# A fused pre-norm attention gate and FFN: transposes on TensorE, single-bank similarities, written-out engine orders

## The diff under test

All keys and all `z2T` are transposed on TensorE, through one PSUM bank `ptr`, and copied out by VectorE or ScalarE; tables say which engine normalises and which copies for each slot and half. The similarities are split by half: three single banks in place of two double ones, one maximum per half. The LoRA transpose moves from `psm` to `psf`. The loops over slots become lists of calls, one list for each engine. For slot 15 the layer norm's mean and variance of `h` are worked out from sums taken earlier, the exponentials run on ScalarE, and `h`, `z2tok`, `z2T`, the base matmul, the last addition and the store are done in two halves of 512 columns.

```diff
+NORM = "DDDDDDDPADAAAAPAADAPPADPPDPPPAAD"
+EVAC = "DDDADADADADDDDDAAAADADDADADDAADA"
+ZEVAC = "AAAADAADDDDDADA"
...
-    cmax = sb("cmax", [128, NP, 4], F32)
+    cmax = sb("cmax", [128, NP, 8], F32)
...
-    psq = [ex.enter_context(nc.psum_tensor(f"psq{i}", [128, 2, 512], F32)) for i in range(2)]
+    psq = ex.enter_context(nc.psum_tensor("psq", [128, 3, 512], F32))
...
-    pst = [psb[:, i, :].bitcast(BF16).rearrange("p (c f) -> p c f", c=NCHUNK) for i in range(2)]
+    ptr = ex.enter_context(nc.psum_tensor("ptr", [128, NCHUNK, 128], BF16))
...
-        def key_transpose(p, s):
-            col, k = 2048 * s + 128 * p, 2 * (p % 2) + s
-            e.wait_ge(k_na, 2 * (p - NPE) + s + 1)
-            e.dma_start(kT[:, :, col:col + 128], ktok[:, k, :], transpose=True).then_inc(d_kt[k], 16)
-
-        def z_transpose(m):
-            e.wait_ge(f_z, m + 1)
-            if m >= 2:
-                e.wait_ge(f_out, m - 1)
-            e.dma_start(z2T[:, m % 2, :, :], z2tok[:, m % 2, :], transpose=True).then_inc(d_zt[m % 2], 16)
...
+        def normalise(p, s):                                  # GpSimd; VectorE and ScalarE have their own
+            e.wait_ge(k_inv, 2 * p + s + 1)
+            if p >= 2:
+                e.wait_ge(k_tr, 2 * (p - 2) + s + 1)
+            e.tensor_tensor(ktok[:, 2 * (p % 2) + s, :], gel(p, s), inv[:, p, s:s + 1].broadcast_to([128, D]),
+                            ALU.mult).then_inc(k_norm["P"], 1)
...
+        def take_bank(evacuated):                             # TensorE
+            if bank_user:
+                e.wait_ge(*bank_user[-1])
+            bank_user.append(evacuated)
...
         def key_transposes(p, s):
-            e.wait_ge(k_nd, 2 * p + s + 1)
+            e.wait_ge(*normed(p, s))
...
+            take_bank(keys_in(p, s))
             for c in range(NCHUNK):
-                mm = e.transpose(pst[s][:, c, :], ktok[:, 2 * (p % 2) + s, 128 * c:128 * c + 128], ident[:, :])
+                mm = e.transpose(ptr[:, c, :], ktok[:, 2 * (p % 2) + s, 128 * c:128 * c + 128], ident[:, :])
             mm.then_inc(k_tr, 1)
+        def z_transposes(m):
+            e.wait_ge(f_z, m + 1)
+            take_bank(z_in(m))
+            for c in range(NCHUNK):
+                mm = e.transpose(ptr[:, c, :], z2tok[:, m % 2, 128 * c:128 * c + 128], ident[:, :])
+            mm.then_inc(f_ztr, 1)
...
-            if n >= 2:
-                e.wait_ge(q_red, n - 1)
+            if n >= 3:
+                e.wait_ge(q_red, n - 2)
             for c in range(NCHUNK):
-                for s in range(2):
-                    mm = e.matmul(psq[n % 2][:, s, 0:w], kT[:, c, 128 * m:128 * m + 128],
-                                  kT[:, c, 2048 * s + 512 * i:2048 * s + 512 * i + w], start=(c == 0),
-                                  stop=(c == NCHUNK - 1 and not last), skip_group_check=True)
+                mm = e.matmul(psq[:, n % 3, 0:w], kT[:, c, 128 * m:128 * m + 128],
+                              kT[:, c, 2048 * s + 512 * i:2048 * s + 512 * i + w], start=(c == 0),
+                              stop=(c == NCHUNK - 1 and not last), skip_group_check=True)
...
-        for j in range(LAST):
-            if j < NPE:
-                key_transposes(j, 0)
-                key_transposes(j, 1)
-            if j < NP:
-                similarity_step(j, 0)
...
+        ema_square_sum(); key_transposes(0, 0); similarity(0, 0, 0); key_transposes(0, 1)
+        similarity(0, 0, 1); key_transposes(1, 0); similarity(1, 0, 0); key_transposes(1, 1)
+        key_transposes(2, 0); similarity(1, 0, 1); key_transposes(2, 1); similarity(2, 0, 0)
...
+        similarity(12, 1, 1); similarity(12, 2, 0); similarity(12, 2, 1); base(7); similarity(12, 3, 0)
+        lora_out(7); similarity(12, 3, 1); similarity(13, 0, 0); base(8); lora_gate(9); lora_out(8)
...
+        similarity(15, 3, 1); lora_gate(14); base(13); lora_out(13); base(14); gated_transpose(14)
+        z_half(0); z_half(1); lora_out(14); lora_gate(15); base_half(0); base_half(1)
+        gated_transpose(15); lora_half(0); lora_half(1)
...
-            out = smax[:, m:m + 1] if NSTEP[m] == 1 else cmax[:, m, i:i + 1]
-            e.tensor_reduce(out, psq[n % 2][:, :, 0:w], axis=AX.XY, op=ALU.max).then_inc(q_red, 1)
+            e.reduce_max(cmax[:, m, 2 * i + s:2 * i + s + 1], psq[:, n % 3, 0:w], axis=AX.X).then_inc(q_red, 1)
```

More of the change, by code:

```diff
@@ L37, in step_width, with turn @@
     return 512 if i < m // 4 else 128 * (m % 4 + 1)
-def dma_turns(p):
-    return sum(1 for q in range(NPE, p + 1) if q % 2 == p % 2)
+def turn(table, t):
+    return table[:t + 1].count(table[t])
 def build_program():
@@ L129, in build_program @@
     tgTb = sb("tgTb", [128, 2, 128], BF16)
-    psq = [ex.enter_context(nc.psum_tensor(f"psq{i}", [128, 2, 512], F32)) for i in range(2)]
+    lsg = sb("lsg", [128, 1], F32)
+    lmg = sb("lmg", [128, 1], F32)
+    lt = sb("lt", [128, 2], F32)
+    lvx = sb("lvx", [128, 1], F32)
+    lvg = sb("lvg", [128, 1], F32)
+    lxg = sb("lxg", [128, 1], F32)
+    lc = sb("lc", [128, 1], F32)
+    lc2 = sb("lc2", [128, 1], F32)
+    lq = sb("lq", [128, 1], F32)
+    psq = ex.enter_context(nc.psum_tensor("psq", [128, 3, 512], F32))
     psb = ex.enter_context(nc.psum_tensor("psb", [128, 2, 512], F32))
@@ L170, in base_bank, with normed, keys_in, z_in @@
     def base_bank(m):
-        return psq[0] if m == NP - 2 else psb
+        return psq[:, 0:2, :] if m == NP - 2 else psb[:, :, :]
+    def normed(p, s):
+        return k_norm[NORM[2 * p + s]], turn(NORM, 2 * p + s)
+    def keys_in(p, s):
+        return k_evac[EVAC[2 * p + s]], turn(EVAC, 2 * p + s)
+    def z_in(m):
+        return f_zev[ZEVAC[m]], turn(ZEVAC, m)
     def sp_program(e):
@@ L184, in load_other, with constants_in @@
                         xd[2048 + 128 * p:2048 + 128 * p + 128, :]).then_inc(d_xo[p % NXO], 16)
+        def constants_in():
+            e.dma_start(ident[:, :], idd).then_inc(d_id, 16)
+            e.dma_start(maskm[:, :], mmd).then_inc(d_mm, 16)
+            e.dma_start(masko[:, :], mod).then_inc(d_mo, 16)
+            e.dma_start(wm[:, :], wmd).then_inc(d_wm, 16)
         def store(m):
@@ L201, in sp_program, with store_half @@
[L201 to L217, removed]
+        def store_half(o):
+            e.wait_ge(t_add, o + 1)
+            e.dma_start(yd[128 * NP - 128:128 * NP, 512 * o:512 * o + 512],
+                        gm[:, NXM - 1, 512 * o:512 * o + 512]).then_inc(d_y[NXM - 1], 16)
@@ L241, in weights, with var1, rstd1, shift1 @@
             e.dma_start(vPb[:, :], vpd).then_inc(d_vp, 16)
-        def rstd(p):
+        def var1(p, s):
+            e.wait_ge(k_mv, 2 * p + s + 1)
+            e.tensor_tensor(ve[:, p, s:s + 1], mv[:, p, s, 1:2], ceps[:, 0:1], ALU.add).then_inc(k_ve, 1)
+        def rstd1(p, s):
+            e.wait_ge(k_ve, 2 * p + s + 1)
+            e.tensor_tensor(rs[:, p, s:s + 1], ve[:, p, s:s + 1], cmh[:, 0:1], ALU.pow).then_inc(k_rs, 1)
+        def shift1(p, s):
+            e.wait_ge(k_rs, 2 * p + s + 1)
+            e.tensor_scalar(nb[:, p, s:s + 1], mv[:, p, s, 0:1], rs[:, p, s:s + 1], -1.0,
+                            ALU.mult, ALU.mult).then_inc(k_nb, 1)
+        def floor1(p, s):
+            e.wait_ge(k_sq, 2 * p + s + 1)
+            e.tensor_scalar(sm[:, p, s:s + 1], ss[:, p, s:s + 1], 1e-24, None, ALU.max).then_inc(k_sm, 1)
+        def inverse1(p, s):
+            e.wait_ge(k_sm, 2 * p + s + 1)
+            e.tensor_tensor(inv[:, p, s:s + 1], sm[:, p, s:s + 1], cmh[:, 0:1], ALU.pow).then_inc(k_inv, 1)
+        def var(p):
             e.wait_ge(k_mv, 2 * p + 2)
             e.tensor_tensor(ve[:, p, :].unsqueeze(2), mv[:, p, :, 1:2], ceps[:, :].unsqueeze(2),
[L246 to L249, removed]
+                            ALU.add).then_inc(k_ve, 2)
+        def rstd(p):
+            e.wait_ge(k_ve, 2 * p + 2)
+            e.tensor_tensor(rs[:, p, :], ve[:, p, :], cmh[:, :], ALU.pow).then_inc(k_rs, 2)
+        def shift(p):
+            e.wait_ge(k_rs, 2 * p + 2)
             for s in range(2):
@@ new lines, in lines @@
+        def lines():
+            e.wait_ge(t_x, 1)
+            e.wait_ge(k_sq, 2 * NP - 1)
+            e.tensor_scalar(lmg[:, :], lsg[:, :], 1.0 / D, None, ALU.mult).then_inc(t_ln, 1)
+            e.wait_ge(t_ln, 1)
+            e.tensor_scalar(lt[:, 0:1], lmg[:, :], lmg[:, :], -1.0, ALU.mult, ALU.mult).then_inc(t_ln, 1)
+            e.tensor_scalar(lt[:, 1:2], lmg[:, :], mv[:, NP - 1, 0, 0:1], -1.0, ALU.mult, ALU.mult).then_inc(t_ln, 1)
+            e.tensor_tensor(lvx[:, :], mv[:, NP - 1, 0, 1:2], ceps[:, 0:1], ALU.add).then_inc(t_ln, 1)
+            e.wait_ge(t_ln, 3)
+            e.tensor_scalar(lvg[:, :], ss[:, NP - 1, 0:1], 1.0 / D, lt[:, 0:1], ALU.mult, ALU.add).then_inc(t_ln, 1)
+            e.tensor_scalar(lc[:, :], lxg[:, :], 1.0 / D, lt[:, 1:2], ALU.mult, ALU.add).then_inc(t_ln, 1)
+            e.wait_ge(t_ln, 6)
+            e.tensor_scalar(lc2[:, :], lc[:, :], 2.0, None, ALU.mult).then_inc(t_ln, 1)
```

(229 more changed lines are left out.)

333 lines of the change are left out of this document (193 added, 140 removed).

## The program it belongs to

```python
# x: (4, 4096, 1024) float32, layer norm without weights
def attn(x):                              # called on layernorm(x)
    out = gelu(x)                         # tanh form
    out_norm = out / norm(out)
    ema_sim = out_norm @ (ema / norm(ema))
    sim = out_norm @ out_norm.T           # per batch, 4096 x 4096
    seq_sim = max over s < t of sim[t, s] # row 0 takes ema_sim
    fam = w_seq * seq_sim + (1 - w_seq) * ema_sim
    gate = 1 - alpha + alpha * exp(-tau * fam)
    return out * gate[..., None]
def ffn(x):                               # called on layernorm(x)
    gate = softmax(x @ gate_w.T)          # 8 experts
    t = einsum('nh,erh->ner', x, lora_U)  # rank 16
    return x @ W.T + einsum('ne,eor,ner->no', gate, lora_V, t) / 16
h = x + attn(layernorm(x))
y = h + ffn(layernorm(h))
```

## Where the time went without the edit

| what | value |
|---|---|
| time, median of 3 runs | 265.02 us (264.0 to 265.87) |
| the profiled execution, its time and span | 264.64 us, 262.6 us |
| TensorE matmul busy | 212.8 us (81%), 1282 instructions |
| TensorE weight load busy | 110.3 us (42%) |
| VectorE busy | 182.4 us (69%), 380 instructions |
| ScalarE busy | 127.4 us (49%), 159 instructions |
| GpSimd busy | 94.7 us (36%), 189 instructions |
| chain that ended last | TensorE 57%, VectorE 18%, issue 8%, DMA 7%, GpSimd 5%, ScalarE 2% |

### Profiler output for the unedited kernel

How to read it: one execution, slowest core, us unless ns; L and a number is a source line. 1 busy time by engine, 2 the same in 40 slices (tenths; PEclk the granted TensorE clock), 3 DMA queues, 4 the chain that set the end, 5 groups by cost and what they waited for, 6 DMA issues and landing times.

```text
span 262.6 us, 4566 instructions; the slowest of 8 cores (260.2 to 262.6 us)
## 1 busy us (share of the span) xinstructions
PE 212.8 (81%) x1282; PEld 110.3 (42%) x1282; DVE 182.4 (69%) x380; ACT 127.4 (49%) x159; POOL 94.7 (36%) x189
## 2 busy tenths in 40 slices
PE   0006267397988989999999999999999999999492
PEld 0005243233454544445454544445445445444140
DVE  2558899277889888989888878684564745646431
ACT  2194765947678577765756565646153200200200
POOL 0383463334462725527071706234140120210320
PEclk9999995769999999999999999999999999999859
DMA  5899999989998998899955542706644040140321
GB/s 155 285 314 298 220 174 237 134 211 192 199 228 178 261 178 232 227 188 262 133 170 113 169 80 83 122 0 147 56 119 83 0 121 0 42 81 0 120 82 80
DMA packets 54376, 39.21 MB, mean 149 GB/s; under 512 B 47056, under 2 KB 47056, under 8 KB 54352
## 3 DMA queue, kind: packets, MB, share of 16 engines
q1 hardware_dynamic: 51264, 36.18, 59.7%
q0 software_dynamic: 2224, 2.64, 7.2%
q10 hardware_dynamic: 864, 0.11, 0.3%
HBM read 22.16 MB, written 8.39 MB: 116 GB/s over the span
## 4 chain that ended last, share of the span: by engine, by line
PE 57%; DVE 18%; issue 8%; DMA 7%; POOL 5%; ACT 2%; DVEq 1%; SPq 0%; POOLq 0%; ACTq 0%
PE psq L342 36%; PE psb L380 15%; DMA z2T<-z2tok 4%; DVE st L451 3%; DVE st L452 3%; DMA xo<-x 3%; DVE gm L499 2%; PE psb L395 2%; PE psf L364 2%; DVE cmax L460 2%; DVE hst L502 1%; DVE hst L503 1%; POOL lexp L277 1%; DVE gm L545 1%; ACT z2tok L660 1%
## 5 line engine op out<-in xcount | busy, mean ns | idle before, releaser
L342 PE MATMUL psq<-kT 128*128 128x512 bf16 (+3 forms) x640 | 129.8, 355 | 4.6 <-ACT kT L654 4.6
L342 PEld LDWEIGHTS psq<-kT 128*128 128x128 bf16 x640 | 53.5, 99 | 55.5 <-issue 8.9
L380 PE MATMUL psb<-wTb,z2T 128*128 128x512 bf16 x240 | 57.9, 397 | 1.9 <-DVE gm L545 1.9
L460 DVE TENSOR_REDUCE cmax<-psq 128x1 f32<-128x1024 f32 (+3 forms) x36 | 38.9, 1083 | 16.1 <-PE psq L342 9.6
L667 ACT ACTIVATE tgTb<-psm 128x128 bf16<-128x128 f32 x16 | 4.4, 272 | 69.5 <-PE psm L386 69.5
L380 PEld LDWEIGHTS psb<-wTb,z2T 128*128 128x128 bf16 x240 | 23.8, 102 | 30.6 <-issue 7.8
L277 POOL TENSOR_TENSOR lexp<-cE,lsub 128x8 f32<-128x8 f32 x16 | 26.4, 1651 | 21.9 <-DVE lsub L513 21.9
L650 ACT ACTIVATE ktok<-gm,inv 128x1024 bf16<-128x1024 f32 x13 | 14.9, 1148 | 30.3 <-POOL inv L258 30.3
L262 POOL TENSOR_TENSOR gx<-cE,gt 128x1 f32<-128x1 f32 x16 | 9.4, 590 | 44.0 <-DVE gt L486 44.0
L632 ACT ACTIVATE gm<-xm,nb,rs 128x1024 f32<-128x1024 f32 x16 | 19.6, 1227 | 9.9 <-POOL nb L251 9.9
L660 ACT ACTIVATE z2tok<-gm,hnb,hrs 128x1024 bf16<-128x1024 f32 x16 | 19.8, 1236 | 8.4 <-POOL hnb L270 8.4
(11 more groups left out here) (78 smaller groups left out, 232.9 us busy)
## 6 DMA issues: line engine op xcount, KB each, us to landing
xm<-x SPq DMA_DIRECT2D x16, 512.0 KB, 7.0
xo<-x SPq DMA_DIRECT2D x16, 512.0 KB, 6.4
y<-gm SPq DMA_DIRECT2D x16, 512.0 KB, 3.5
wTb<-wt POOLq DMA_DIRECT2D x1, 2048.0 KB, 35.7
kT<-ktok SPq DMA_TRANSPOSE x26, 3.3
ugb<-ug POOLq DMA_DIRECT2D x1, 272.0 KB, 20.7
vPb<-vp POOLq DMA_DIRECT2D x1, 256.0 KB, 36.2
z2T<-z2tok SPq DMA_TRANSPOSE x16, 4.7
```

The lines of the kernel that those rows point to most:

```text
L342: mm = e.matmul(psq[n % 2][:, s, 0:w], kT[:, c, 128 * m:128 * m + 128], kT[:, c, 2048 * s + 512 * i:2048 * s + 512 * i + w], start=(c == 0 ...
L380: e.matmul(ps[:, o, :], z2T[:, m % 2, c, :], wTb[:, c, 512 * o:512 * o + 512], start=(c == 0), stop=False, skip_group_check=True)
L460: e.tensor_reduce(out, psq[n % 2][:, :, 0:w], axis=AX.XY, op=ALU.max).then_inc(q_red, 1)
```

## On the chip

The edit saved 1.3% of the run time.

The changed kernel takes 261.75 us (median of 4 runs, 261.4 to 262.13) against 265.43 us for the kernel before on the same chip: a ratio of 0.9871, 95% interval 0.9828 to 0.9913. It is faster, by 3.7 us; 15 us were forecast. The profiled execution took 261.71 us, its slowest core's span is 260.2 us.

A forecast was written before the change was run, and what follows sets the result against it. The prediction took TensorE to set the end from about 100 us on, waiting for inputs before that. Sum: 265 + 22 (transposes) - 25 (early idle) - 5 (clock) - 7 (end) = 250 us, range 241 to 260.

The forecast's parts named there:

- Transposes cost 22 us of TensorE: All stages: 42 added groups of eight transposes at about 0.52 us each add 22 us to TensorE, the bounding engine.
- About 25 us of early idle time come back: Early span: keys per half slot, written-out orders and FFN work shifted later recover about 25 us of TensorE's idle time.
- about 40 us: Start of the kernel: the first 15 us plus later idle time and throttled clock cost TensorE about 40 us.
- VectorE's load fits, since it falls late: VectorE, whole span: about 27 us more work makes 209 us busy, which still fits because its load falls late.
- The clock gives about 5 us: TensorE's early stretches: a denser TensorE recovers about 5 us of throttled clock.
- The end saves about 7 us: End of the kernel: the transfer, the statistics and the halves of the last slot save about 7 us.
- The other side: VectorE's list and the single transpose bank delay early keys; idle time stays, ending near 278 us; chance of slower 0.12.

## Review

### Why the prediction was right in direction and wrong in size

The forecast was 250 us, with 241 to 260; measured were 261.75 us. **The main cause of the outcome: the early idle time of TensorE that was to pay for the transposes came back only in part (9.5 of 25 us), so everything up to the last similarity step lost 4.1 us, and the whole gain lies behind that step, 6.3 us.** Of these, 2.9 us hang on the treatment of the last slot: with slot 15 put back to whole tiles, and all else left changed, the kernel took 266.09 us against 265.98 us before, a ratio of 1.0001 (0.9979 to 1.0023). The 3.4 us that were still saved at the end and the loss before it about cancel there.

Point by point:

- *Transposes cost 22 us of TensorE.* Nearly right as work: a group of eight takes 0.445 us, 42 groups 18.7 us. As time it was too much: with seven of eight transposes left out the kernel took 255.84 us, 5.9 us less than with them (4.6 us by the ratios to the kernel before), where their work is 18 us. TensorE then idled 8.0 us between 50 and 160 us (2.4 us with them), beside a VectorE that is 94% busy.
- *About 25 us of early idle time come back.* **This is the step that failed.** TensorE's idle time in the first 100 us went from 39.2 to 29.7 us: 9.5 us. Of the "about 40 us" that the start costs, 24.8 us lay in the first 30 us, in which TensorE waits for the first keys, and 24.1 us of those are still there: a first key goes through load, statistics, gelu, norm and normalisation, and though its transposes start at 17.55 us in place of 20.1 us (medians of the cores), TensorE gained only 0.7 us by 30 us. Of the 14.4 us between 30 and 100 us 8.8 us came back. The forecast took most of the sum over all stages for recoverable without asking, stage by stage, what ended the wait.
- *What holds that start* is not settled. Taking 5.1 us of statistics from VectorE in the first four slots gave 262.24 us, and issuing the weights later on GpSimd 261.39 us: neither moves the end. Nor do the transposes hold it: with seven of eight transposes left out the first 512-column step starts at 42.7 us in place of 43.4 us. The trace shows the single waits (for the first normalised key 7.4 us, then some of 1 to 3 us behind each copy or normalisation), so a chain of latencies is likely, but no run shortened it, and the cause stays open.
- *VectorE's load fits, since it falls late.* Wrong in place. Its 197.1 us are less than the 209 forecast, but they fall early: 102.2 of the 110 us between 50 and 160 us, 91.4 before. With one transpose of eight and the maxima over half of the columns, the time fell on from 255.84 to 252.7 us (by 5.1 us by the ratios, as the two ran on different chips): VectorE holds part of that stretch as soon as TensorE has less to do. Even with both of these left out the kernel stays above the forecast.
- *The clock gives about 5 us.* About right: 3.5 us before the last stage, as an estimate. Busy time times the missing part of the granted clock between 30 and 75 us is 11.94 x 0.17 + 20.69 x 0.14 = 4.9 us before and 16.14 x 0.09 = 1.5 us after. The granted clock rose where TensorE's idle gaps went.
- *The end saves about 7 us.* Right: 24.7 us behind the last similarity step became 18.4 us, 6.3 us less. The halves and the statistics worked out ahead carry a little under half of it: with slot 15 whole (transposed on TensorE all the same) that rest takes 21.3 us.
- *The other side,* 278 us if no idle time is recovered, was too dark: up to the last step the change did lose, but 4.1 us (236.5 to 240.6 us), and TensorE waits 3.0 us in all for its single transpose bank.

With the measured terms the sum is 265 + 18.7 - 9.5 - 0.7 (idle between 100 and 240 us) - 3.5 (clock) - 6.3 = 263.7 us, against 261.75 measured; 2 us are not accounted for.

Moving transposes from DMA to TensorE was not a mistake in itself. With z2T back on DMA, and 6.7 us less work on TensorE, the kernel took 264.67 us: in the slowest core TensorE waited 5.8 us for the transfers, longest for slots 0 and 14, and its granted clock fell to 0.93 and 0.94 in two stretches where it was 1.00. The lists were written for a copy of 0.7 or 1.0 us behind each group, not for a transfer of 3.1 us; lists written for DMA weren't tried.

### What to carry to other kernels

Idle time is recoverable only as far as the wait that ends it can be moved: split it by stage, and leave out the time until the first input has gone through its chain. Before work is moved onto the bounding engine, look at the second busiest engine in the same stretch, not in the whole span; with both near full, 18 us taken from TensorE gave back 5 to 6 us here, and 16.7 us then taken from VectorE as well a further 3 to 5 us. And look at the end first: behind the last step of the bounding loop the wait on the chain of one slot can't be filled with the work of later slots, and here all that was gained lay there.

### What the runs showed of the hardware that was not expected

A normalisation on GpSimd holds up some instructions of VectorE. From the timelines of the changed kernel, start and length:

```profile
122.35 1.89 POOL L326 TENSOR_TENSOR ktok<-go,inv 128x1024 bf16<-128x1024 f32 x1 [0.20 <-POOL inv L294]
...
122.82 2.50 DVE L648 SCALAR_TENSOR_TENSOR gm<-gm,gate,xm 128x1024 f32<-128x1024 f32 x1 [0.17 <-DVE gate L641]
...
125.25 0.74 DVE L591 TENSOR_SCALAR ktok<-gm,inv 128x1024 bf16<-128x1024 f32 x1
...
129.92 1.89 POOL L326 TENSOR_TENSOR ktok<-gm,inv 128x1024 bf16<-128x1024 f32 x1
...
130.89 1.48 DVE L591 TENSOR_SCALAR ktok<-go,inv 128x1024 bf16<-128x1024 f32 x1
```

The update of h takes 2.50 us beside a normalisation on GpSimd and 1.28 us elsewhere; a normalisation on VectorE takes 1.48 us beside one, 0.74 us alone; GpSimd's own stays at 1.89 us. In all four such meetings of the changed kernel (2.50, 2.62, 1.48 and 2.04 us) VectorE's instruction began second and ended 1.1 us (update) or 0.6 us (normalisation) after GpSimd's, about as if it had waited for GpSimd to finish. VectorE's statistics and its copies and maxima out of PSUM kept their 0.64 to 0.70 us beside GpSimd. So a normalisation given to GpSimd, meant to save VectorE 0.74 us, can cost it more than that when the two meet: the four meetings cost 4.6 us, the nine normalisations save 6.7 us. The Trainium skill, GPSIMD Engine Reference, section 1 (Specifications), says that GpSimd's interfaces to SBUF are shared with VectorE, with contention for instructions with two SBUF inputs or in a two-port mode; the trace agrees, with 2.50 against 1.28 us.

Eight transposes on TensorE cost far less than eight times the length of one: 0.445 us, 0.056 us each, in a dense stretch at a granted clock of 1.00. The Trainium skill, TensorE: Matmul & The Clock Gate, part 4 (PE-mode transpose), gives about 275 ns for one within a kernel; a single record here lasts 0.22 to 0.23 us on average, near that figure, but records overlap, and in a dense stretch the starts decide.
